# Cross attention: the maxima's job and the score matmuls of a step change places

**Profiler page.** The page is one execution under the profiler, slowest core; times in us unless marked ns, Lnnn a source line. Parts: engine busy times, 40 slices in busy tenths (PEclk is TensorE's granted clock), DMA queues, the critical chain, the costliest instruction groups (busy, mean ns, idle before and its releaser), DMA issues. The chain is left out here.

```text
span 2599.2 us, 50396 instructions
## 1 busy us (share of the span) xinstructions
PE 2266.3 (87%) x20266; PEld 1321.3 (51%) x20266; DVE 1482.8 (57%) x2181; ACT 1201.2 (46%) x2396; POOL 131.4 (5%) x150
## 2 busy tenths in 40 slices
PE   7999999999996588888867999998729999999966
PEld 4666666656664133333325666666504445554433
DVE  4443542543541788888833545545337777777636
ACT  3433433432431388888861222222106777777721
POOL 1011010110110000000000000000000000000000
PEclk9999999999998699999998999999759999999986
DMA  6634544544434233333414000010162333333120
GB/s 229 192 122 131 185 146 122 188 138 136 161 110 122 63 80 89 76 80 73 94 52 175 12 18 17 19 20 10 18 120 47 72 72 72 69 67 71 39 84 29
DMA packets 145167, 235.26 MB, mean 91 GB/s; under 512 B 77066, under 2 KB 87034, under 8 KB 144988
## 3 DMA queue, kind: packets, MB, share of 16 engines
q1 hardware_dynamic: 144988, 232.77, 33.5%
HBM read 149.47 MB, written 79.07 MB: 88 GB/s over the span
## 5 line engine op out<-in xcount | busy, mean ns | idle before, releaser
L1566 DVE TENSOR_REDUCE xa_mxp<-xa_mps 128x2 f32<-128x1000 f32 (+1 forms) x704 | 785.7, 1146 | 223.5 <-PE xa_mps L1408 174.6
L1525 ACT ACTIVATE xa_p<-xa_sps 128x448 f32<-128x448 f32 (+1 forms) x1536 | 751.1, 541 | 320.6 <-PE xa_sps L1461 308.3
L1461 PE MATMUL xa_sps<-xa_qst,xa_kst 50*128 50x224 f16 (+2 forms) x3072 | 357.9, 263 | 68.7 <-ACT xa_p L1525 66.5
L1408 PE MATMUL xa_mps<-xa_kst,xa_qst 48*128 48x500 f16 (+3 forms) x1536 | 296.7, 399 | 98.1 <-DMA xa_kst<-xa_const 87.7
L1447 PE MATMUL xa_ops<-xa_p,xa_v 128*32 128x224 f32 x6144 | 368.5, 358 | 0.0
L1461 PEld LDWEIGHTS xa_sps<-xa_qst,xa_kst 50*128 50x128 f16 (+2 forms) x3072 | 167.5, 98 | 338.0 <-ACT xa_p L1525 301.2
L291 DVE SCALAR_TENSOR_TENSOR kv_klo<-kv_kps,kv_khi 128x500 f16<-128x500 f32 x96 | 65.1, 679 | 336.2 <-ACT kv_khi L246 336.2
L1447 PEld LDWEIGHTS xa_ops<-xa_p,xa_v 128*32 128x32 f32 x6144 | 164.0, 109 | 155.9 <-issue 53.6
L219 PE MATMUL kv_vps<-kv_whi,kv_chi 128*128 128x256 f16 (+1 forms) x768 | 209.8, 273 | 14.1 <-ACT kv_vout L255 13.9
L246 ACT ACTIVATE kv_khi<-kv_kps 128x500 f16<-128x500 f32 x96 | 56.4, 587 | 335.6 <-PE kv_kps L209 335.6
L219 PE MATMUL kv_vps<-kv_wlo,kv_chi 128*128 128x256 f16 (+1 forms) x768 | 209.4, 273 | 0.0
(11 more groups left out here) (182 smaller groups left out, 2547.7 us busy)
## 6 DMA issues: line engine op xcount, KB each, us to landing
kv_ctx<-in_ctxT SPq DMA_DIRECT2D x64, 750.0 KB, 9.2
scr_v<-kv_vout SPq DMA_DIRECT2D x32, 824.0 KB
xa_v<-scr_v SPq DMA_DIRECT2D x32, 824.0 KB
scr_k<-kv_khi SPq DMA_DIRECT2D x64, 375.0 KB
xa_kst<-scr_k SPq DMA_DIRECT2D x64, 281.2 KB, 3.9
xa_kst<-scr_k SPq DMA_DIRECT2D x32, 562.5 KB
scr_k<-kv_klo SPq DMA_DIRECT2D x32, 375.0 KB
scr_x<-sa_x SPq DMA_DIRECT2D x16, 256.0 KB
```

The lines of the kernel that those rows point to most:

```text
L1408: mm = pe.matmul(mps[bank][row:row + n, 512 * r:512 * r + NP], qst[ut][b:b + CR, a0, cols], kst[ut][b:b + CR, a0, keys(part)], start=True, ...
L1461: mm = pe.matmul(sps[(n + r) % SR][0:rows_of(k), s * QG:(s + 1) * QG], kst[u][b:b + KR, a0, ch], qst[u][b:b + KR, a0, :], start=True, stop ...
L1525: nc.scalar.activation(p[0:rows, n % PR, :], sps[n % SR][0:rows, 0:QP], ACT.Exp).then_inc(p_sb, 1)
L1566: return nc.vector.tensor_reduce(dst, src, AX.X, ALU.max)
```

**Starting point.**

| what | value |
| --- | --- |
| time, median of three runs | 2596.68 us (2595.76 to 2600.64) |
| profiled execution | 2601.11 us, span 2599.2 us |
| busy over the span: TensorE, VectorE, ScalarE | 2266.3, 1482.8, 1201.2 us |
| busy in 330 us of the first cross attention: TensorE, VectorE, ScalarE | 288.12, 291.08, 271.33 us |
| busy in 420 us of the second: TensorE, VectorE, ScalarE | 418.45, 325.27, 300.81 us |
| granted TensorE clock in both stretches | 1.00 |
| TensorE waits in those 330 us | 41.9 us, 113 times, all of the scores on `xa_p` (ScalarE) |
| TensorE waits listed in those 420 us | none |

**Computes.**

```python
def _L1_xattn_ref(q, k, v, w_q, w_k, w_v, w_out, mask):
    ...
    scores = jnp.einsum('bghnd,bgsd->bghns', query, key) / D_HEAD ** 0.5
    scores = jnp.where(mask, scores, jnp.finfo(scores.dtype).min)
    attention = jax.nn.softmax(scores, axis=-1)
    out = jnp.einsum('bghns,bgsd->bghnd', attention, value)
    ...
    return out @ w_out.T
```

**Patch.** In a step of a window, the call of `scores` is moved from in front of the maxima's job (with its transposes, where it has them) to behind it. PV stays at the end of odd steps. The waits inside the calls move with them; nothing else changes.

```diff
                     it, ut = (i, 1) if u == 0 else (i + 1, 0)
                     for k in range(NCH):
-                        scores(w, i, u, h, k)
                         n = 2 * NJ * (w + 1) + (h if last else NJ * h + k)
...
                                 mm = mm if other is None else other
                             mm.then_inc(m_ps, 1)
+                        scores(w, i, u, h, k)
                         if k % 2 == 1:
                             for back in (3, 2):
```

**After the run.** Slower: a run takes 1.5% more time than it did.

The changed kernel takes 2636.99 us in the median of four executions (2627.98 to 2646.88) against 2597.68 us before, also the median of four: 1.0153 times as long, 95% interval 1.0131 to 1.0176, slower by 39 us. The four executions lie in two places, with a mean granted TensorE clock beside each: 2627.98 and 2628.70 us at 0.947, 2645.28 and 2646.88 us at 0.939 and 0.937. The profile shows the one of 2646.88 us (span 2645.0 us).

What follows compares the result with a forecast made beforehand. TensorE's in-order queue, with one wait on ScalarE per pair of steps, was taken to set the pace in both cross attentions. Terms of 16 and 15 us gave 31 us added; the forecast was 2626 us, range 2608 to 2640.

Steps and rivals of the forecast that it cites:

- a job between the odd and the next even scores is paid, and one between even and odd scores is hidden: TensorE's queue, both cross attentions: job 9 paid, 0.34 and 0.55 us to PV; job 10 hidden in the exponential's wait.
- The four swaps in steps 0 to 3 and 6 to 9: Swaps of paid and hidden jobs in both cross attentions; four of the swaps were called about even.
- job 10 would cost 0.33 us and about 0.5 us a half: Step 10, both cross attentions: hidden job becomes paid, some 0.33 us in the first and about 0.5 us in the second.
- job 4 with its transposes, paid in place of job 5: Swap behind PV, at most 0.76 us to the next scores: estimated 0.2 us more in the first, nothing in the second.
- The sum of 31 us: Both cross attentions, 30 halves each: 30 x 0.53 = 16 us and 30 x 0.5 = 15 us, 1.2% of the whole.
- The strongest way to the other side: Jobs behind PV overlap its tail: near 2595 us, or 2585 us with more overlap; chance of faster 0.08.
- VectorE would be clear in time: VectorE gets a pair's jobs closer together, but its backlog should clear before a buffer is wanted; nothing added.

**Why the kernel became slower, and what of the prediction held.**

The main cause is shown: moving the score matmuls behind the maxima's job brings job 10 out of TensorE's wait for the exponential. A half of a cross attention has 12 steps; each has score matmuls, steps 0 to 10 have one job for the maxima, and every odd step ends with PV, the product with the values. TensorE works its queue in order, and in each pair of steps the odd scores start no sooner than 1.00 us after the even ones, when the first exponential has freed a score buffer. Before, job 10 ran inside that time; after, it stands ahead of the even scores, and since step 11 has no job, nothing takes its place: TensorE idles 0.63 us there in the first cross attention and 0.44 us in the second. Steps 10 and 11 went from 2.22 to 2.55 us and from 2.44 to 2.96 us. With that one step changed in the kernel before, it took 2621.79 us, 24 us more than the 2597.81 us beside it. With step 10 alone put back in the changed kernel it took 2607.30 us, and with steps 4, 5 and 10 put back 2597.88 us, 1.0007 times the time before (0.9997 to 1.0016).

The Trainium skill, TensorE: Matmul & The Clock Gate, section Step-by-step: what each phase is for, says that only weight loads are pulled ahead and that matmuls stay in program order. By that rule a job put in front of the scores delays them, and the trace agrees: the scores of step 10 start 0.33 us behind the start of job 10.

Point by point:

- **That a job between the odd and the next even scores is paid, and one between even and odd scores is hidden.** Right. The four swaps in steps 0 to 3 and 6 to 9 were called even; with steps 4, 5 and 10 put back, these four stay changed and the time is that of before. The hiding has a limit, which the second cross attention of the kernel before already reaches: no wait was listed there, and job 10 filled the time from even to odd scores to the end (1.04 us).
- **That job 10 would cost 0.33 us and about 0.5 us a half.** Measured 0.33 and 0.52 us.
- **That job 4 with its transposes, paid in place of job 5, would cost 0.2 us a half in the first cross attention and nothing in the second.** Measured over steps 2 to 5: 5.05 to 5.23 us in the first, 5.73 to 5.74 us in the second. The size was an estimate without a working, and two parts that it did not have add up to it: the pair of steps 4 and 5 itself grew by 0.30 and 0.13 us, and 0.12 us came back ahead of it, as job 4 starts some 0.11 us sooner behind PV than the scores did (0.79 us after PV's start against 0.90 us). That this term came out is in part luck.
- **The sum of 31 us.** The halves grew by 0.52 us in each cross attention, 60 x 0.52 = 31 us, and the two executions with a mean clock of 0.947 took 2628 us. With the time before, the sum gives 2628 us as well; the 2626 us forecast lie below it, and no reason was given.
- **The strongest way to the other side, that jobs behind PV overlap its tail.** It did not come about beyond that 0.11 us: job 10 starts 0.90 us after PV, as the scores had. Its price was also summed wrongly: a third of 0.34 and 0.55 us in five pairs of 30 halves is 45 us and would have ended near 2583 us, not 2595 us.
- **That VectorE would be clear in time.** Right in the changed kernel: no job waits for VectorE in the 330 and 420 us looked at. It is close: with steps 4, 5 and 10 put back, a job waited for it once in each half, 0.47 us in the row shown, and 0.05 us of that showed in the pair.
- **The step that failed is what was left out: TensorE's clock.** The sum had no term for it. In two of the four executions the mean clock was 0.937 and 0.939 and the time some 18 us longer, so the median, 2636.99 us, lies 11 us above the 2626 us forecast, though the order of the queue cost what was forecast. These two executions, 2645.28 and 2646.88 us, lie above the range of 2608 to 2640 us; that the median fell inside it is in part luck. The profile shows one of the two: in the last window of the first cross attention, which has no jobs, the clock fell to half for the rest of the stage, a pair of steps took 3.33 us where the same pair takes 2.19 us at full speed, and some 14 us went there. Of the 18 us, the other 4 us are not located; executions of the kernel before differ by as much (2595.76 to 2600.64 us).

What lets the clock fall is not shown. With matmuls added in every step of the last window, four executions took 2629.69 to 2632.06 us, all at a mean clock of 0.947 or 0.948, and with matmuls added in its even steps alone the four took 2627.54 to 2635.98 us; this points to how little that window leaves TensorE to do. But a window with little to do does not always lose the clock. Of the six kernels profiled without added matmuls there, it fell in three: for the rest of the stage in the changed kernel, and for some 3 us each in the changed kernel with step 10 put back and in the kernel before with step 10 alone changed. In the kernel before as it is, and in the changed one with steps 4 and 10 put back and with steps 4, 5 and 10 put back, it kept 1.00, although the window has the same matmuls in nearly the same order in all six. What ran ahead of the window and when it came differ among them, and no run varied either alone.

**What to carry to other kernels.**

In an in-order queue with one wait per round, list what lies inside the wait and what outside; a swap of two calls is worth the difference of the two lists, and an odd one at the end of the round (here a step without a job) decides it. To undo a part of such a change, put back the whole round, not one call: with steps 4 and 10 put back but not 5, three pieces of work fell into one wait and overran it, and the second cross attention took 538.6 us in place of 532.8 us. Where a stage ends in a stretch with less work, look at the granted clock there in several executions before the median is put down to the change alone.

**What the runs showed of the hardware.**

The granted clock of TensorE fell from 1.00 to 0.50 in a stretch in which TensorE was never idle for longer than 0.63 us: it was busy 3.18 us of the 5 us from 1336 to 1341 us, with score matmuls and PV running in turn. In the last window of the kernel before, the same work kept 1.00 (15.07 us busy from 1320 to 1340 us) in the execution that was profiled, and with matmuls added (18.33 of 20 us busy) it kept 1.00 too. Executions of one program differ as well: the changed kernel had a mean clock of 0.947 twice, 0.939 and 0.937.

TensorE's busy column did not show which work was free. In 420 us of the second cross attention it showed 418.45 us before, with 4596 matmuls and no wait listed, and 407.90 us after, with 4455 matmuls and 24 waits. Job 10 is part of that full column; where it stood it cost next to nothing, and where it was moved to it cost 0.52 us a half. The Trainium skill, Trainium Kernel Development and Optimization, section Performance Expectations, calls matmul busy time a bad metric for how close a kernel is to roofline, because matmuls are pipelined; the trace agrees that they overlap, as in the second cross attention job 10 is busy for 0.62 us and the scores behind it start 0.55 us after its start.
